# A deformable and a second convolution layer: half of the second layer's VectorE work in another place of VectorE's order

**Trace summary.** How to read it: one execution, slowest core, us unless ns; L and a number is a source line. 1 busy time by engine, 2 the same in 40 slices (tenths; PEclk the granted TensorE clock), 3 DMA queues, 4 the chain that set the end, 5 groups by cost and what they waited for, 6 DMA issues and landing times.

```text
span 3932.6 us, 48341 instructions
## 1 busy us (share of the span) xinstructions
PE 3566.5 (91%) x15780; PEld 2458.3 (63%) x15780; DVE 2953.3 (75%) x7820; ACT 1927.7 (49%) x4220; POOL 2323.9 (59%) x1804
## 2 busy tenths in 40 slices
PE   5999999999999999999999999999999999998710
PEld 4666666666666666666766666666666667665500
DVE  3888887878777878787877787777777778777542
ACT  2555555454544555545554545454545455544332
POOL 2667766666665667666666566656666557666200
PEclk9999999999999999999999999999999999999965
DMA  4899888888878898888888788887888788888489
GB/s 177 285 326 334 306 310 296 284 282 288 305 271 282 296 308 283 297 281 291 290 292 299 275 284 293 279 293 275 304 287 297 267 277 297 271 295 289 176 321 414
DMA packets 348907, 1137.96 MB, mean 289 GB/s; under 512 B 36976, under 2 KB 108272, under 8 KB 348528
## 3 DMA queue, kind: packets, MB, share of 16 engines
q0 software_dynamic: 254464, 924.96, 68.0%
q1 hardware_dynamic: 94192, 209.91, 14.4%
HBM read 1057.65 MB, written 77.07 MB: 289 GB/s over the span
## 4 chain that ended last, share of the span: by engine, by line
PE 69%; DVE 10%; DMA 8%; issue 7%; POOL 4%; ACT 2%; SPq 0%; ACTq 0%; DVEq 0%
PE bank L975 27%; PE bank L940 21%; PE bank L964 8%; DVE comb L531 7%; PE bank L1002 5%; POOL slots L369 4%; DMA slots<-in_table,idx 3%; PE bank L992 3%; PE bank L1012 3%; DMA result<-slots 1%; DVE ybuf L579 1%; DMA result<-x1r 1%; PE bank L950 1%; DVE st_y L582 1%; ACT z_s L769 1%
## 5 line engine op out<-in xcount | busy, mean ns | idle before, releaser
L369 POOL DMA_INDIRECT slots<-in_table,idx x1792 | 2316.2, 1292 | 1338.1 <-DVE comb L531 837.4
L531 DVE SCALAR_TENSOR_TENSOR comb<-slots,wts,comb 128x256 f32<-128x256 f32 (+1 forms) x5376 | 2171.1, 478 | 199.0 <-ACT comb L783 190.2
L975 PE MATMUL bank<-samp,w_def 128*128 128x448 f32 x4032 | 1604.7, 541 | 0.0
L975 PEld LDWEIGHTS bank<-samp,w_def 128*128 128x128 f32 x4032 | 760.6, 191 | 609.2 <-issue 588.0
L783 ACT ACTIVATE comb<-slots,wts 128x256 f32<-128x256 f32 (+1 forms) x1792 | 818.4, 511 | 496.4 <-DMA slots<-in_table,idx 493.7
L798 ACT ACTIVATE samp<-bank,nrm_n 128x448 f32<-128x448 f32 (+1 forms) x1008 | 584.2, 608 | 865.3 <-PE bank L964 861.9
L940 PE MATMUL bank<-win_h,w_zh 128*128 128x480 f32 x1568 | 643.2, 410 | 11.5 <-DVE slots L614 6.2
L964 PE MATMUL bank<-ident,comb 128*128 128x128 f32 x3584 | 491.0, 278 | 133.2 <-DVE comb L531 103.6
L964 PEld LDWEIGHTS bank<-ident,comb 128*128 128x128 f32 x3584 | 418.7, 143 | 306.3 <-DVE comb L531 149.1
L940 PE MATMUL bank<-win_h,w_zl 128*128 128x480 f32 x1568 | 598.1, 381 | 0.0
L940 PE MATMUL bank<-win_l,w_zh 128*128 128x480 f32 x1568 | 595.9, 380 | 0.0
(11 more groups left out here) (128 smaller groups left out, 1792.8 us busy)
## 6 DMA issues: line engine op xcount, KB each, us to landing
slots<-in_table,idx POOLq DMA_INDIRECT x1792, 6.4
xres<-in_x SPq DMA_DIRECT2D x56, 448.0 KB, 8.3
x_d<-x1r SPq DMA_DIRECT2D x56, 448.0 KB, 10.9
y_d<-ybuf SPq DMA_DIRECT2D x112, 224.0 KB, 4.8
ahead<-in_x SPq DMA_DIRECT2D x49, 448.0 KB, 4.7
raw<-in_x SPq DMA_DIRECT2D x40, 448.0 KB, 4.6
slots<-y_d SPq DMA_DIRECT2D x15, 784.0 KB, 7.5
slots<-x_d SPq DMA_DIRECT2D x10, 784.0 KB, 9.1
```

The lines of the kernel that those rows point to most:

```text
L369: pool.indirect_dma_start(slots[0:rows, t % SLOTS, :, :].rearrange("p a c -> p (a c)"), None, table.rearrange("e a c -> e (a c)"), bass.In ...
L531: ins = v.scalar_tensor_tensor(comb[0:rows, t % COMBS, :], slots[0:rows, t % SLOTS, corner, :], wts[0:rows, s % RING, corner // 2, corner ...
L975: ins = t.matmul(out_ps[(2 * s + m) % 3][:, 0:GP], w_def[:, c, k, m * P:(m + 1) * P], samp[:, n % 3, c, :], start=(k == 0 and c == 0), sto ...
```

**Old kernel.**

| | before |
|---|---|
| time, median of 3 (lowest to highest) | 3931.96 us (3925.72 to 3934.74) |
| profiled execution: own time, span | 3934.47 us, 3932.6 us |
| PE busy | 3566.5 us (91%) |
| VectorE (DVE) busy | 2953.3 us (75%) |
| GpSimd (POOL) busy | 2323.9 us (59%) |
| ScalarE (ACT) busy | 1927.7 us (49%) |
| granted TensorE clock, mean | 0.964 |
| 600 to 3600 us: PE busy, granted clock, DMA share | 2896.91 of 3000 us, 0.99, 0.83 |

**Task.**

```python
# x: (8, 256, 56, 56) float32
x = x + deform_conv(gn(x))    # layer 0: 3x3 deformable, K = 9 taps; offsets and mask from 7x7 depthwise + 1x1 convs
x = x + wavelet_conv(gn(x))   # layer 1

# layer 0, per tap k and output pixel: four corners at data-dependent places
sampled = (corner(y0, x0) + corner(y0, x0+1) + corner(y0+1, x0) + corner(y0+1, x0+1)) * mask
out = einsum('bckhw,ock->bohw', sampled, weight) + bias

# layer 1: haar details at half size, resized up, a 1x1 conv, batch norm, relu
enhanced = concatenate([x, up(cH), up(cV), up(cD)], axis=1)
y = einsum('bchw,oc->bohw', enhanced, conv_w)
out = relu(batch_norm(y) * gamma + beta)    # mean and variance over the whole batch
```

**Patch.** VectorE's second half of the second layer no longer stands behind the sums of tap 8, but behind the sums of the next group's tap 0 and ahead of `split` and of the sums of tap 1. In the last group, which has no next one, its place stays. The orders of the other engines are the same.

```diff
-                    if s >= NG + 1 and k in (6, 8):
-                        second_layer(s - NG - 1, (6, 8).index(k))
+                    if s >= NG + 1 and k == 6:
+                        second_layer(s - NG - 1, 0)
                     for i, (n, q) in enumerate(ahead_in(s)):
                         if k == (7, 5)[i]  and len(ahead_in(s)) == 1 or k == (5, 7)[i] and len(ahead_in(s)) == 2:
                             look_ahead(n, q)
                 if s + 1 < G:
                     combine(s + 1, 0)
+                if s >= NG + 1:
+                    second_layer(s - NG - 1, 1)
+                if s + 1 < G:
                     if s + LAG + 1 < G:
                         split(s + LAG + 1)
                     combine(s + 1, 1)
```

**Predicted.** TensorE was taken to bound the kernel, working 97% of 600 to 3600 us. Of 96.7 us of its waits nearly all goes, 5 us kept back: 3932 - 92 = 3840 us, range 3822 to 3882 us.

**Effect.** Change in run time: -2.5%.

| | before | after |
|---|---|---|
| time, median of 4 | 3933.35 us (3925.72 to 3935.46) | 3832.98 us (3826.44 to 3835.45) |
| ratio after / before | | 0.9746, 95% interval 0.9727 to 0.9764 |
| span of the profiled execution | 3932.6 us | 3829.0 us |
| granted clock of the profiled execution, mean | 0.964 | 0.968 |

The account below looks back on a forecast made before the run.

Parts of the forecast that it names:

- TensorE bounds the kernel, and its longest recurring stop is the wait for tap 0's sums: Between 600 and 3700 us: TensorE works 97% to 3600 us; tap 0's transposes wait 46 times for sums, 96.7 us in all.
- VectorE's idle wait of 5.88 us for the product causes the stop, not its work: At the addition into `ybuf`: VectorE, ready at 2045.3, idles 5.88 us for TensorE's product; tap 0's sums follow, TensorE stands 2.29 us.
- The sums end some 4.6 us before TensorE wants them, and nothing new ends last at tap 1: At group change: tap 0's sums end near 2050.3; tap 1's sums near 2058.5, wanted near 2061.9.
- The slots come free sooner, which evens the gathers out: At the gathers: slots come free 7 us sooner, evening the gathers out; no separate gain was given.
- The strongest way to the other side: Shorter groups press gathers; the moved half delays tap 1's sums in some 40 groups: 3970 us; slower by over 0.2%: 0.04.
- Of 96.7 us nearly all goes; I keep 5 us back: Sum of TensorE's waits for tap 0's sums: 96.7 us nearly all removed, 5 us kept for groups where another wait takes over.

**Why the kernel became faster, and how the prediction stood.**

The main cause, shown: VectorE takes its instructions in order, and ahead of the sums for the next group's tap 0 stood an addition that waited for a product of TensorE's, which was made late. TensorE then found the sums not ready. From group 8 to group 53 these stops were 78.3 us in all, 35 times; with the change they are 0.3 us. Most of the gain, 102.8 us of the 103.6 us between the two traced spans (100.4 us between the medians, ratio 0.9746), lies in 33 of those groups. They are called plain here: they neither prepare the next image's statistics nor convolve the half-size map (`half_rows`) at their end. In them 75.7 us were stops and 27.1 us longer busy time of TensorE behind the stops.

- "TensorE bounds the kernel, and its longest recurring stop is the wait for tap 0's sums": right. With the stop gone TensorE was busy for 62.00 of the 62.00 us of a plain group, which before took 64.50 us at full clock.
- "VectorE's idle wait of 5.88 us for the product causes the stop, not its work": right, and shown from two sides. In the view of waits VectorE's 233.4 us of idle ahead of that addition are gone with the change. With VectorE's old order and only the product issued one tap earlier on TensorE, the kernel took 3842.84 us (ratio 0.9772, interval 0.9737 to 0.9807). With only the addition and its statistics moved and the resize left in the old place it took 3828.35 us (ratio 0.9735). In the plain groups each way of taking the wait out from ahead of the sums is worth the same: 2054.9 us, 2055.0 us, and 2055.0 us with the change. As whole kernels they need not be equal: the medians of the two lie 14.5 us apart and their four times do not overlap (3834.73 to 3848.66 and 3823.10 to 3831.98), and why stays open. The Trainium skill, "TensorE: Matmul & The Clock Gate", section "Architectural detail: the array is 16× 32×32, not 1× 128×128", calls the queue of VectorE strict first-in, first-out; the trace before agrees, for the sums whose products were done at 2046.36 us began only at 2052.37, behind the waiting addition.
- "The sums end some 4.6 us before TensorE wants them, and nothing new ends last at tap 1": right. They ended 4.7 us ahead. Those of tap 1 ended 4.6 us ahead, where I had 3.4 (2058.5 for 2061.9): the moved half was put to end at 2053.5, but behind sums that end at 2050.3 its 2.5 us end at 2052.8.
- "The slots come free sooner, which evens the gathers out": they do come free sooner, but it is no part of the gain. With the gathers held back 39 times by up to 8 us the kernel took 3837.51 us (ratio 0.9756, interval 0.9724 to 0.9787), and its plain groups 2055.8 us against 2055.0.
- "The strongest way to the other side: the gathers are pressed, tap 0's products come late and the moved half delays tap 1's sums, some 3970 us": did not happen. VectorE did wait longer for ScalarE's products of the gathered data (179.6 us in place of 119.2), but TensorE's waits for sums are 0.3 us.
- "Of 96.7 us nearly all goes; I keep 5 us back": mis-sized. The stretch I had summed ran on into the last two groups, where TensorE waits for sums at several taps; 18.4 us of the 96.7 lay there and mostly stayed (15.5 us after). What could go was 78.3 us.
- The clock: missing from the sum. In 12 of the 33 plain groups the granted clock, a mean over its two levels of 2.4 and 1.2 GHz, fell behind the stop: it was 0.50 in the 3.25 us right behind one of them, and that group's busy time was 63.81 us in place of 62.21. Over the 12 groups this is some 20 us. The other 7 us are 0.22 us in each of the 33 groups, time around the stop in which neighbouring instructions no longer overlap. Neither is left in these groups after the change. The Trainium skill, the same page, section "Part 1: The HAM clock gate", says that activity releases the throttle and idleness brings it back; the trace agrees in the 12 groups, while in 21 others a stop of like length left the clock at 1.00.

So 3840 us came close to the measured 3833 partly because two errors offset each other: the removed standing time was predicted as 92 us and was about 78, and 27 us of busy time behind the stops (20 of them the clock) were not counted.

That a stop of TensorE brings the slower clock was tested by itself. With the change in place and TensorE alone made to wait for tap 1's sums before tap 0's transposes, the plain groups went back to 2154.3 us (2157.8 in the kernel before, 2055.0 with the change), with 11 of 33 at 0.97. The kernel as a whole took 3989.46 us (ratio 1.0142), more than the old one, because in 7 groups that prepare the next image's statistics this wait was up to 10.5 us; they took 518.4 us together in place of 470.8. Why the clock fell behind some stops and not behind others of the same length stays open.

**What to carry to other kernels.**

On an engine that runs in order, look at what stands behind an instruction that waits for another engine, not only at how long its own engine works: here an engine that was busy 75% of the time held up the one at 91%. Either end can be mended: the waiting instruction put behind work that is ready, or the product issued earlier on the engine that makes it. Here both took the whole stop out of the plain groups. When adding up waits that a change should remove, cut the stretch to where that one wait recurs, and count in what follows each stop: here 27 us on top of 76 in the plain groups.

**What the runs showed of the hardware that was not expected.**

- A stop of TensorE of 2.2 to 2.4 us was at times enough for the granted clock to fall: 12 of 33 plain groups in the kernel before, 11 of 33 with the stop put back, none of 33 without it. In one such group the first 8 transposes behind it took 1.97 us in place of 1.09.
- Gathers that were held back 39 times by up to 8 us changed the 33 plain groups by 0.8 us in 2055.
